# Routing of the batches interleaved, row stores begun earlier, and PSUM banks split four to two

## The diff under test

Row scores get four banks in place of three and key scores two in place of three. The steps of each batch get slots of their own (batches 0 and 1 interleaved, batch 2 complete at slot 565, where it ran to 589, batch 3 from 606 in place of 608), the variance and its inverse root get a buffer per batch, and batch 0's stores begin two fills earlier and end in the last unit; batch 1's stand one fill earlier. The slots in the table count from slot 524.

```diff
-    ROWS, MROWS = 3, 2 * 2 * TB
+    ROWS, KEYS, MROWS = 4, 2, 2 * 2 * TB
...
-        var, rstd, msq = sb("var", [P, TB]), sb("rstd", [P, TB]), sb("msq", [P, TB])
+        var, rstd, msq = sb("var", [P, NB, TB]), sb("rstd", [P, NB, TB]), sb("msq", [P, TB])
...
-        ps2 = [pb(f"ps2_{k}", [P, BANK]) for k in range(3)]
+        ps2 = [pb(f"ps2_{k}", [P, BANK]) for k in range(KEYS)]
...
-        AT = {("A", 0): 0, ("A", 1): 1, ("H", 0): 4, ("H", 1): 5, ("power",): 8, ("normed", 0): 10, ("normed", 1): 11,
-              ("Y", 0): 13, ("Y", 1): 14, ("L",): 17, ("ranks",): 18, ("picks",): 19, ("exp",): 19, ("R",): 21}
-        SINCE = (0, 22, 44, 84)
+        CHAIN = (("A", 0), ("A", 1), ("H", 0), ("H", 1), ("power",), ("normed", 0), ("normed", 1), ("Y", 0), ("Y", 1),
+                 ("L",), ("ranks",), ("picks",), ("exp",), ("R",))
+        AT = ((0, 1, 3, 4, 6, 10, 11, 13, 14, 16, 17, 19, 19, 21), (5, 6, 8, 9, 12, 14, 15, 18, 20, 23, 24, 25, 25, 27),
+              (22, 23, 26, 27, 28, 31, 32, 34, 35, 37, 38, 39, 39, 41), (82, 83, 85, 86, 88, 90, 91, 93, 94, 96, 97, 98, 98, 100))
...
-                d = SLOTS * u + q - (NFILL - LEAD) - SINCE[b]
-                out += [(b,) + step for step, at in AT.items() if at == d]
+                d = SLOTS * u + q - (NFILL - LEAD)
+                out += [(b,) + step for step, at in zip(CHAIN, AT[b]) if at == d]
...
-            if u == NUNIT - 1 and f >= 4:
-                return [(0, f - 4)]
-            late = {(NUNIT, 0): [(0, i) for i in range(NF - 4, TB)], (NUNIT, 1): [(1, i) for i in range(TB)],
-                    (NUNIT + 1, NF - 1): [(2, i) for i in range(TB)]}
+            late = {(NUNIT - 1, f): [(0, f - 1)] for f in range(3, NF)}
+            late[NUNIT - 1, 2] = [(0, 0), (0, 1)]
+            late[NUNIT, 0] = [(1, i) for i in range(TB)]
+            late[NUNIT + 1, NF - 1] = [(2, i) for i in range(TB)]
...
-                if n >= 3:
-                    pe.wait_ge(s_ex, n - 2)
-                bank = ps2[n % 3]
+                if n >= KEYS:
+                    pe.wait_ge(s_ex, n - KEYS + 1)
+                bank = ps2[n % KEYS]
```

More of the change, by code:

```diff
@@ L560, in power @@
                 pool.wait_ge(s_hv, b + 1)
-                pool.tensor_tensor(rstd[:, :], var[:, :], net.mhalf[:, 0:TB], ALU.pow).then_inc(s_pow, 1)
+                pool.tensor_tensor(rstd[:, b, :], var[:, b, :], net.mhalf[:, 0:TB], ALU.pow).then_inc(s_pow, 1)
             def send(b, i):
@@ L834, in _ @@
                         w = sum(s1 - s0 for _, s0, s1, _ in P2[f])
-                        act.activation(probs[:, hu, f % 3, 0:w], ps2[n % 3][:, 0:w], ACT.Exp,
+                        act.activation(probs[:, hu, f % 3, 0:w], ps2[n % KEYS][:, 0:w], ACT.Exp,
                                        scale=DK ** -0.5).then_inc(s_ex, 1)
@@ L911, in project @@
                 ch.link(dve.tensor_tensor(msq[:, :], mv[:, :, 0], mv[:, :, 0], ALU.mult))
-                dve.scalar_tensor_tensor(var[:, :], msq[:, :], RMS_EPS, mv[:, :, 1], ALU.add, ALU.add).then_inc(s_hv, 1)
+                dve.scalar_tensor_tensor(var[:, b, :], msq[:, :], RMS_EPS, mv[:, :, 1], ALU.add, ALU.add).then_inc(s_hv, 1)
             def normed(b, h):
@@ L917, in normed @@
                 for i in range(4 * h, 4 * h + 4):
-                    ins = dve.scalar_tensor_tensor(y[:, b, i, 0:D], net.U[:, b * TB + i, :], rstd[:, i:i + 1],
+                    ins = dve.scalar_tensor_tensor(y[:, b, i, 0:D], net.U[:, b * TB + i, :], rstd[:, b, i:i + 1],
                                                    net.w["norm2_w"][:, :], ALU.mult, ALU.mult)
```

## The computation

```python
def layer(x):
    h = x + attention(rms_norm(x, norm1_w), Wq, Wk, Wv, Wo)   # rope, causal softmax, heads share keys in groups
    return h + moe(rms_norm(h, norm2_w), ...)

def moe(x):
    logits = x @ router_w + router_b
    topv, topi = jax.lax.top_k(logits, 2)
    topw = jax.nn.softmax(topv, axis=-1)
    # each token: sum over its two experts of topw * (silu(x@W1+b1) * (x@W2+b2)) @ W3 + b3

x = x + 0.5 * layer(layernorm(x))
x = x + mamba_both_ways(layernorm(x))
x = x + 0.5 * layer(layernorm(x))
```

## The kernel as it stood

| | before |
|---|---|
| median of 3 runs | 2832.31 us (2832.25 to 2833.94) |
| profiled execution, its own time | 2831.7 us |
| its span in the trace | 2829.9 us |
| mean granted TensorE clock | 0.896 |
| busy share of the span: PE, DVE, ACT, POOL | 81%, 80%, 56%, 51% |
| 300 to 450 us (middle of the first `attn_core`), of 150 us: PE, DVE, ACT busy | 143.73, 144.75, 118.34 us |
| 580 to 590 us, of 10 us: PE, DVE, ACT, POOL busy | 0.74, 1.58, 1.02, 7.97 us |
| 630 to 640 us, of 10 us: PE, DVE, ACT, POOL busy | 0.17, 0.87, 0.00, 3.55 us |

### Its profile

One profiled execution on the slowest core, in us unless ns is written; L12 is line 12 of the kernel. 1 busy time (PEld: TensorE's weight loads), 2 busy tenths in 40 slices (PEclk: granted clock), 3 DMA queues, 4 the chain that ended last, 5 costly groups with the idle time before them and its releaser, 6 DMA issues. The chain is left out here.

```text
span 2829.9 us, 37845 instructions
## 1 busy us (share of the span) xinstructions
PE 2290.9 (81%) x12282; PEld 1078.3 (38%) x12282; DVE 2258.8 (80%) x4784; ACT 1579.3 (56%) x2424; POOL 1439.4 (51%) x1148
## 2 busy tenths in 40 slices
PE   4699999845995598888888988776599999844995
PEld 2133333334883233333333333233133333433884
DVE  5698999644876399999999999956599999644875
ACT  4177777513663655647556656424277777612663
POOL 4133432263443189888998998863112222273443
PEclk9599999857997699999999999998599999857998
DMA  2454221015774055545555555520200000014774
GB/s 72 141 191 152 92 81 43 7 42 184 225 230 148 32 183 171 184 172 179 178 182 173 186 172 181 182 100 19 79 20 25 25 28 20 6 42 164 234 232 169
DMA packets 126644, 349.91 MB, mean 124 GB/s; under 512 B 33072, under 2 KB 42480, under 8 KB 119536
## 3 DMA queue, kind: packets, MB, share of 16 engines
q1 hardware_dynamic: 115216, 324.14, 34.2%
q0 software_dynamic: 9984, 20.99, 2.0%
q10 hardware_dynamic: 1248, 2.36, 0.3%
HBM read 284.24 MB, written 63.18 MB: 123 GB/s over the span
## 5 line engine op out<-in xcount | busy, mean ns | idle before, releaser
L1875 POOL TENSOR_TENSOR ms_hc<-ms_hs,ms_Cs 128x1024 f32<-128x1024 f32 x256 | 620.3, 2443 | 62.5 <-DVE ms_hs L1841 32.9
L1593 PE MATMUL ms_psY<-ms_hc,identf 128*128 128x512 f32 x1024 | 511.4, 623 | 39.4 <-POOL ms_hc L1875 38.5
L1841 DVE TENSOR_TENSOR_SCAN ms_hs<-ms_dA,ms_psB 128x1024 f32<-128x1024 f32 x208 | 475.5, 2286 | 8.2 <-ACT ms_dA L1757 1.0
L835 ACT ACTIVATE f0c_probs<-f0c_ps 128x512 f32<-128x512 f32 x576 | 311.1, 599 | 171.3 <-PE f0c_ps L688 168.7
L835 ACT ACTIVATE f1c_probs<-f1c_ps 128x512 f32<-128x512 f32 x576 | 311.2, 599 | 142.0 <-PE f1c_ps L688 139.4
L1757 ACT ACTIVATE ms_dA<-ms_delta,ms_negA 128x1024 f32<-128x1024 f32 x208 | 235.1, 1142 | 133.2 <-DVE ms_hs L1841 133.1
L1593 PEld LDWEIGHTS ms_psY<-ms_hc,identf 128*128 128x128 f32 x1024 | 194.3, 196 | 251.5 <-issue 147.8
L1835 DVE TENSOR_TENSOR ms_psB<-ms_psB,ms_du 128x1024 f32<-128x1024 f32 x208 | 252.1, 1212 | 4.3 <-PE ms_psB L1583 3.2
L671 PE MATMUL f0c_ps<-f_KS,f_QS 48*128 48x512 bf16 (+3 forms) x768 | 217.7, 351 | 28.3 <-PEq L2013 22.6
L671 PE MATMUL f1c_ps<-f_KS,f_QS 48*128 48x512 bf16 (+3 forms) x768 | 216.5, 348 | 27.7 <-PEq L2013 22.3
L858 DVE CUSTOM_DVE_ANT_0 f0c_masked<-f0c_ps,f0c_cmask 128x384 f32<-128x384 f32 (+3 forms) x512 | 215.6, 487 | 6.2 <-PE f0c_ps L671 4.7
(11 more groups left out here) (423 smaller groups left out, 4479.2 us busy)
## 6 DMA issues: line engine op xcount, KB each, us to landing
ms_Cs<-c_rows SPq DMA_DIRECT2D x256, 512.0 KB, 4.4
f_experts<-expert_parts SPq DMA_DIRECT2D x46, 1536.0 KB, 7.5
ms_Bs<-c_rows SPq DMA_DIRECT2D x48, 512.0 KB, 3.8
token_rows<-f0c_zero SPq DMA_DIRECT2D x64, 272.0 KB, 3.5
f_tokens<-token_rows SPq DMA_DIRECT2D x46, 272.0 KB, 2.9
expert_parts<-f0c_parts SPq DMA_DIRECT2D x8, 1536.0 KB, 6.2
f_QS<-q_parts SPq DMA_DIRECT2D x128, 48.0 KB
f_QS<-q_parts SPq DMA_DIRECT2D x192, 32.0 KB
```

The costliest lines, as they stand in the source:

```text
L835: act.activation(probs[:, hu, f % 3, 0:w], ps2[n % 3][:, 0:w], ACT.Exp, scale=DK ** -0.5).then_inc(s_ex, 1)
L1593: ins = pe.matmul(psY[:, hf], net.identf[:, :], hc[k % HCR][:, hf], start=(n == 0), stop=(n == NS - 1), skip_group_check=True)
L1841: dve.tensor_tensor_scan(hs[k % HSR][:, way], decay[:, way], fed[:, way], 0.0, ALU.mult, ALU.add).then_inc(s_sc, 1)
L1875: pool.tensor_tensor(hc[k % HCR][:, :], hs[k % HSR][:, :], Cs[k % CR][:, :], ALU.mult).then_inc(s_hc, 1)
```

## Expected

VectorE's row maxima bound the kernel up to the last unit, then GpSimd's row stores; 2 x (8.5 + 2) = 21 us off 2832 gave 2811 us, range 2796 to 2830.

## Timing with the edit

New time over old: 1.0084, so slower.

| | before | after |
|---|---|---|
| median | 2832.28 us (4 runs) | 2855.15 us (2854.55 to 2856.71, 4 runs) |
| ratio after / before | | 1.0084, 95% interval 1.0069 to 1.0099 |
| profiled execution's span | 2829.9 us | 2854.9 us |
| mean granted TensorE clock | 0.896 | 0.896 |

The kernel is slower by 0.84%, 23 to 24 us, where 21 us less was forecast. Three instants cut each `attn_core` into stretches: the first and the last time GpSimd splits a unit's maxima (units 0 and 15, the steady part), the start of the last exponential, and the start of the last row store. All are instruction starts in the trace, in us.

What follows compares the result with a forecast made beforehand.

Steps and rivals of the forecast that it cites:

- The tail would be about 11.5 us shorter per layer: Behind the last unit: six batch 0 stores (7.6 us), a 1.7 us power operation and a 2.0 us wait go.
- The sentence that the stores of batch 0 start behind the last unit: GpSimd's stores of batches 0 and 1 start behind the last unit; at 579.39 six of batch 0 are left.
- Three chains ahead of the last unit's end: Three chains instead of two and a bit pass ahead of slot 576 in TensorE's queue; last unit ends 2 to 4 us later.
- 8 to 9: Net gain in us per layer: the shorter stretch behind the last unit less the last unit's later end.
- Two key banks would cost about what a fourth row bank gives: Steady part: a fourth row bank gives VectorE perhaps 2 us per layer; two key banks may cost as much.
- ScalarE's idle fifth of the steady part: ScalarE idle about a fifth of that stretch, the reason given for taking the way to slower as unlikely.
- The way to slower that I named: Late-released exponentials make ScalarE the limit: 0.05 us per slot over 1,152 slots, 58 us, near 2873 us; slower by over 0.2%: 0.11.

## Looking back

### Why the prediction was wrong

The main cause of the measured outcome: two banks for the key scores (which ScalarE's exponentials read), in place of three. Alone, with four banks for the row scores (which VectorE's maxima read) and the old schedule, they made the kernel 1.18% slower, 33 us. The new schedule with three and three banks made it 0.40% faster, 11 us. Together that is 0.78% slower, close to the 0.84% measured for both.

- **The tail would be about 11.5 us shorter per layer, since six stores, a power operation and a wait leave it.** Right in size and nearly in kind: 11.5 and 10.3 us in the changed kernel, 10.4 and 10.5 us with the schedule alone. Five of the six stores leave it; the last of batch 0's still starts at 604.88 us, just behind the last exponential. The sentence that the stores of batch 0 start behind the last unit misread the trace: ten of its sixteen start from 553.85 us on, within the unit, and six are left, as the sum had it.
- **Three chains ahead of the last unit's end would cost 2 to 4 us per layer.** Somewhat too little: 5.3 and 3.9 us with three key banks. With the measured tail that makes 5 to 7 us per layer net and not 8 to 9.
- **Two key banks would cost about what a fourth row bank gives, up to 2 us per layer.** This is the step that failed, and the sum didn't even keep to it: it counted 2 us per layer of gain and put the cost of the key banks at nothing. Measured, the steady part became 18.5 and 15.7 us longer per layer. Most of it is the unit's period, which went from 25.42 to 26.45 us, and 7.1 us are five longer units. I had taken ScalarE's idle fifth of the steady part as slack. It is an average, and ScalarE's idle time in a unit didn't shrink but grew, from 5.1 to 5.9 us in waits of over 0.15 us.
- **The way to slower that I named: each exponential released late behind a value product, ScalarE becomes the limit, 0.05 us more per slot.** It had a chance of 0.11, and it named the right place, but not the right limit. ScalarE was idle more, not less. By its rows, what holds the pace in the first slots of a unit is the round from key score to exponential and back to the bank. The loss was 1.03 us in 36 slots, 0.03 us per slot.

What the loss of the bank does can be followed in one unit, which is 36 slots long; in each slot TensorE issues one key score and one row score, and in some of them value products (exponentials times values). At four places TensorE works through a block of value products of 1.07 us. Behind the block of slot 3, three banks let it issue three key scores in a row, with the row scores between them. Two banks let it issue two, and then it waits for an exponential. Such a wait of 0.46 to 0.53 us follows each of the four blocks, and in slot 7, behind ScalarE's copy of the finished unit, 1.01 us. ScalarE's waits behind the four blocks went from 0.56, 0.69, 0.15 and 0.59 us to 0.78 or 0.79 us each, 1.15 us more together. The row scores stand in the same queue, and VectorE, which has little other slack, waits 1.87 us per unit in place of 0.66 us.

Five units of the changed kernel are about 1.4 us longer still, 27.7 to 28.0 us. In each of them TensorE's granted clock fell to its lower level behind the wait of about 1.01 us: from 2129 to 2133 us of the second layer it was 0.57, and the value products took 1.62 us in place of 1.07. With the copy made in two halves, or the value products put ahead of the key score that waits, that long wait is gone, and the granted clock from 250 to 500 us is 1.00, as in the kernel before, where the changed kernel has 0.97. So about a fifth of the steady part's 34 us goes with a lower clock, which each time followed the same wait. Why the clock fell in these units and not in others with the same wait stays open.

Of the 1.03 us per unit, three runs show the parts. With ScalarE's copy of the finished unit cut down to 8 columns, two key banks still cost 0.80 us against three (25.61 and 24.81 us), so 0.23 us hang on the copy. With the value products of slot 7 issued ahead of the key score that waits behind the copy, the period fell by 0.50 us and the kernel went from 1.0084 to 1.0036 of the time of before. With the row scores issued ahead of the key scores in every slot it got worse (1.015, period 26.70 us), so this order didn't feed VectorE any sooner. That the undivided blocks are what drains two banks is read from the waits behind them, and it isn't the whole: three banks wait there too, 0.56 to 0.69 us at three of the four places. A kernel with these blocks halved wasn't run.

The longer ring of row scores wasn't to blame. With two key banks and only three row banks the kernel was 1.91% slower than before, with four 1.18%. The fourth bank repairs part of what the missing key bank breaks. With three key banks VectorE has only 0.66 us of idle time per unit in waits of over 0.15 us, so little more than that was there for a fourth row bank to win.

The Trainium skill, page "Perfetto Trace Analysis", section "Optimization Strategy", says that the same gap repeating on the engine that should be saturated can mean too few buffers in SBUF or PSUM. This trace agrees: VectorE's gaps of 0.25, 0.66, 0.63 and 0.33 us come back in each unit of 26.45 us, and a third key bank leaves one of 0.66 us. The Trainium skill, page "PSUM — Partial Sum Buffer", section "Engine vs sequencer instructions", says that matmuls start and complete in program order. The trace agrees here too: the value products needed only the copy that ended at 2341.28 us, and started at 2342.14 us behind the key score ahead of them.

One more thing stays open. The stretch with the three chains, from the last split of maxima to the last exponential, grew by 9.1 us in the first layer and 2.7 us in the second, where the schedule with three key banks has 5.3 and 3.9 us. The mean granted clock goes along with it: 0.72 and 0.78 in the two layers of the changed kernel (73.9 and 68.7 us), 0.76 in both with three key banks (70.2 and 69.8 us). That the clock makes the difference, and what makes the clock differ, wasn't tried.

### What to carry to other kernels

Ask of a ring of banks not whether the reader's average load fits, but whether the ring holds enough work while the producer is in its longest block of other work. Here two banks held about 1.1 us of exponentials, against a block of 1.07 us and another 0.49 us from the start of a key score to that of its exponential. That is a question and not a formula: three banks would have covered the two by this count, and ScalarE still waited 0.56 to 0.69 us behind three of the four blocks. And before a bank is taken from one ring for another, look at who already waits: TensorE waited 61.2 us in 250 us for the key banks and VectorE 6.5 us for row scores, so the bank went the wrong way. A clock that is the same on average can differ where it matters: read it for the stretch that lost the time. A change of two independent parts should be measured part by part: the schedule alone was the faster kernel.

### What the runs showed of the hardware

The units of the second layer lock into a period that repeats to 0.01 us from the fourth on, and it is the same for a given bank split under different routing: 25.42 us with three and three in two kernels, 26.45 us with four and two in two kernels that differ in everything behind slot 524. A period read from two rows of one profile thus tells differences of 0.1 us per unit apart, 3 us in the kernel, which the intervals of the times can't. It has to be one that repeats: the changed kernel also has periods of 27.7 to 28.0 us.

TensorE's granted clock can fall to its lower level within a stretch that is otherwise at the upper one. It did so in five units of the changed kernel, each time behind a wait of about 1.01 us for an exponential, and in no unit past the first five periods of either layer with three and three banks. One such fall cost 1.2 to 1.6 us.
